# Feed-forward by Strassen's seven block products, inner channels in four groups

### What is the reference?

```python
# x: (4, 4096, 2048) fp32; 16 query heads, 4 key/value heads of 128; hidden size 8192
def attn(x, wq, wk, wv, wo):
    q, k, v = (x @ wq), (x @ wk), (x @ wv)          # split into heads
    q, k = rms_norm(rope(q)), rms_norm(rope(k))
    probs = softmax(causal(q @ k.T / sqrt(128)))
    return (probs @ v) @ wo
def ffn(x, w_gate, w_up, w_down):                   # (8192, 2048) twice, (2048, 8192)
    gate = einsum('bsd,hd->bsh', x, w_gate)
    up = einsum('bsd,hd->bsh', x, w_up)
    return einsum('bsh,dh->bsd', silu(gate) * up, w_down)
x = x + attn(layernorm(x), wq, wk, wv, wo)
x = x + ffn(layernorm(x), w_gate, w_up, w_down)
```

### Which lines change?

The feed-forward's matrices are cut into 2x2 blocks: output rows in two, inner channels in two, and the 1024 tokens in two of 512. Of each such product seven block products are computed in place of eight. Their operands are blocks and sums or differences of blocks. Weights come 1 MB at a time (`raw`, three buffers, of which two blocks are overwritten by differences, and `scomb`, two buffers, for three sums); token sums stand in `xt` and inside `xa`. The hidden channels run in four groups of 16 chunks (NP = 8 pairs): 8 gate and 8 up units, then 8 down units, each of 7 products of 8 matmuls, in six PSUM banks, so 192 units in all. The gated values are written straight as the seven operands of the down product (`gt`, seven slots for each pair). A down unit adds its part to the partial outputs of two output tiles: those of units 0 to 3 stay in SBUF over the groups (`fr`), those of units 4 to 7 are fetched from the DRAM scratch and parked there again in every group (`fs`, two buffers). The second half's layer norm runs in four parts of 256 tokens in the gate and up units of the first half, and its result goes through a DRAM scratch. PSUM results are combined by ScalarE (copies), GpSimd (two additions in a gate or up unit, four in a down unit) and VectorE. The core of the diff:

```diff
+NRAW = 3
+NG = 4
+NP = HC // NG // 2
...
+        funits = []
+        for b in range(2):
+            for g in range(NG):
+                for i in range(NP):
+                    funits += [(b, g, "G", i), (b, g, "U", i)]
+                for i in range(DK // 2):
+                    funits.append((b, g, "D", i))
...
+        def weight_sums(e, k):
+            e.wait_ge(d_rw[k % NRAW], 32 * (k // NRAW + 1))
+            if k >= 2:
+                e.wait_ge(t_p, 7 * (k - 1))
+            w, s = raw[k % NRAW], scomb[k % 2]
+            two = [[4096, 128], [2048, 2], [1, 1024]]
+            v_chain.mark(e.tensor_tensor(A(s, 0, [[3072, 128], [1024, 2], [1, 1024]]), A(w, 0, two), A(w, 1024, two),
+                                         ALU.add))
+            e.tensor_tensor(s[:, 2048:3072], w[:, 0:1024], w[:, 3072:4096], ALU.add)
+            e.wait_ge(v_ch, v_chain.n)
+            mid = A(w, 1024, [[4096, 128], [1024, 2], [1, 1024]])
+            e.tensor_tensor(mid, mid, A(w, 3072, [[4096, 128], [-3072, 2], [1, 1024]]),
+                            ALU.subtract).then_inc(v_sc, 1)
...
+        def token_sums(e, q):
+            blk2 = [[DK * 1024, 128], [8192, 2], [1024, 2], [1, 512]]
+            at = 2 * q * 1024
+            e.tensor_tensor(A(xt, 4096 + 2 * q * 512, [[12288, 128], [4096, 2], [512, 2], [1, 512]]),
+                            A(xa, at, blk2), A(xa, at + 512, blk2), ALU.add)
+            one = [[DK * 1024, 128], [1024, 2], [1, 512]]
+            v_chain.mark(e.tensor_tensor(A(xt, 2 * q * 512, [[12288, 128], [512, 2], [1, 512]]),
+                                         A(xa, at, one), A(xa, at + 8192 + 512, one), ALU.add))
+            e.wait_ge(v_ch, v_chain.n)
+            mid = A(xa, at + 512, [[DK * 1024, 128], [7680, 2], [1024, 2], [1, 512]])
+            e.tensor_tensor(mid, mid, A(xa, at + 8704, [[DK * 1024, 128], [-8704, 2], [1024, 2], [1, 512]]),
+                            ALU.subtract).then_inc(v_xt, 1)
...
+        def sums(i):
+            return fr[i] if i < 4 else fs[i % 2]
+        def loaded(b, g, i):
+            if i < 4:
+                return d_fr[i], 32 * (b + 1)
+            return d_fl[i % 2], 32 * (2 * (NG * b + g) + (i >= 6) + 1)
+        def slot(i, n, w=1):
+            return gt[:, i * 3584 + n * 512:i * 3584 + (n + w) * 512]
...
+                    if k >= 1 and k + 2 < NF:
+                        e.wait_ge(t_p, 7 * k)
+                        for half in range(2):
+                            e.dma_start(out=raw[(k + 2) % NRAW][:, half * 2048:half * 2048 + 2048],
+                                        in_=weight_piece(k + 2, half)).then_inc(d_rw[(k + 2) % NRAW], 16)
...
+                    e.wait_ge(a_sn, 3 * k + 2)
+                    diff = e.tensor_tensor(m2[:, :], m3[:, :], m2[:, :], ALU.subtract)
+                    if kind == "D":
+                        n = down_no(b, g, i)
+                        f = sums(i)
+                        diff.then_inc(p_ch, 1)
+                        e.wait_ge(p_ch, 2 * n + 1)
+                        e.wait_ge(a_sn, 3 * k + 3)
+                        e.tensor_tensor(mc[:, :], mc[:, :], m2[:, :], ALU.add).then_inc(p_ch, 1)
+                        e.wait_ge(loaded(b, g, i)[0], loaded(b, g, i)[1])
+                        e.tensor_tensor(m2[:, :], m2[:, :], f[:, 1536:2048], ALU.add).then_inc(p_g, 1)
+                        e.wait_ge(p_ch, 2 * n + 2)
+                        e.tensor_tensor(mc[:, :], mc[:, :], f[:, 0:512], ALU.add).then_inc(p_c, 1)
...
+                def weights(k, m, i):
+                    w, s = raw[k % NRAW], scomb[k % 2]
+                    at = {1: (s, 2048), 2: (s, 1024), 3: (w, 0), 4: (w, 3072), 5: (s, 0), 6: (w, 2048),
+                          7: (w, 1024)}[m]
+                    return at[0][:, at[1] + i * 128:at[1] + i * 128 + 128]
+                def moving(kind, m, i):
+                    if kind == "D":
+                        return slot(i, {1: 2, 2: 0, 3: 3, 4: 4, 5: 1, 6: 5, 7: 6}[m])
+                    if m in (1, 6, 7):
+                        at = {1: 0, 6: 4096, 7: 8192}[m] + i * 512
+                        return xt[:, at:at + 512]
+                    at = {2: 0, 3: 512, 4: 8192, 5: 8192 + 512}[m] + i * 1024
+                    return xa[:, at:at + 512]
+                def product(k, m, lo=0, hi=8):
+                    kind = funits[k][2]
+                    x = xbank(k) + {3: 0, 5: 0, 2: 1, 4: 1, 7: 1, 1: 2, 6: 2}[m]
+                    for i in range(lo, hi):
+                        mm = e.matmul(bank(x), weights(k, m, i), moving(kind, m, i),
+                                      start=m in (1, 2, 3) and i == 0, stop=i == 7,
+                                      skip_group_check=m > 3)
+                    if hi == 8:
+                        mm.then_inc(t_p, 1)
...
-                        for dk in range(DK):
-                            for half in range(2):
-                                mm = e.matmul(bank(base + 2 * part + half),
-                                              fring[f % RING][:, dk * 128:dk * 128 + 128],
-                                              xa[:, dk * 1024 + half * 512:dk * 1024 + half * 512 + 512],
-                                              start=dk == 0, stop=dk == DK - 1)
...
+                    x = xbank(k)
+                    e.wait_ge(t_p, 7 * k + 1)
+                    if k:
+                        e.wait_ge(p_g, k)
+                    e.activation(m3[:, :], bank(x), AF.Copy).then_inc(a_sn, 1)
+                    e.wait_ge(t_p, 7 * k + 2)
+                    if k:
+                        e.wait_ge(v_m2, k)
+                    e.activation(m2[:, :], bank(x + 1), AF.Copy).then_inc(a_sn, 1)
+                    e.wait_ge(t_p, 7 * k + 3)
+                    if k:
+                        e.wait_ge(v_c, k)
+                    e.activation(mc[:, :], bank(x + 2), AF.Copy).then_inc(a_sn, 1)
+                    if kind == "G":
+                        q = fs[0]
+                        if i == 0 and k:
+                            e.wait_ge(d_fs[0], 64 * (NG * b + g))
+                        e.wait_ge(t_p, 7 * k + 4)
+                        e.activation(q[:, 1024:1536], bank(x + 1), AF.Silu).then_inc(a_q, 1)
+                        e.wait_ge(t_p, 7 * k + 5)
+                        e.activation(q[:, 512:1024], bank(x), AF.Silu).then_inc(a_q, 1)
+                        e.wait_ge(v_m2, k + 1)
+                        e.activation(q[:, 1536:2048], q[:, 1536:2048], AF.Silu).then_inc(a_q, 1)
+                        e.wait_ge(v_c, k + 1)
+                        e.activation(q[:, 0:512], q[:, 0:512], AF.Silu).then_inc(a_q, 1)
...
+                    if kind == "G":
+                        n = pair_no(b, g, i)
+                        e.wait_ge(t_p, 7 * k + 5)
+                        e.wait_ge(p_c, k + 1)
+                        e.wait_ge(a_q, 4 * n + 2)
+                        tt(mc[:, :], mc[:, :], bank(x), ALU.subtract).then_inc(v_x, 1)
+                        e.wait_ge(t_p, 7 * k + 6)
+                        e.wait_ge(p_g, k + 1)
+                        tt(q[:, 1536:2048], bank(x + 2), m2[:, :], ALU.add).then_inc(v_m2, 1)
+                        e.wait_ge(t_p, 7 * k + 7)
+                        e.wait_ge(v_x, k + 1)
+                        tt(q[:, 0:512], bank(x + 1), mc[:, :], ALU.add).then_inc(v_c, 1)
+                    elif kind == "U":
+                        n = pair_no(b, g, i)
+                        if b == 0 and i == 5:
+                            e.wait_ge(d_xn, 16 * (g + 1))
...
+                        tt(slot(i, 6), bank(x + 1), q[:, 1024:1536], ALU.mult).then_inc(v_b21, 1)
+                        e.wait_ge(t_p, 7 * k + 5)
+                        e.wait_ge(a_q, 4 * n + 2)
+                        tt(slot(i, 5), bank(x), q[:, 512:1024], ALU.mult)
+                        e.wait_ge(p_c, k + 1)
+                        tt(mc[:, :], mc[:, :], bank(x), ALU.subtract).then_inc(v_x, 1)
+                        e.wait_ge(t_p, 7 * k + 6)
+                        e.wait_ge(p_g, k + 1)
+                        ch.mark(tt(m2[:, :], bank(x + 2), m2[:, :], ALU.add))
+                        e.wait_ge(v_ch, ch.n)
+                        e.wait_ge(a_q, 4 * n + 3)
+                        tt(slot(i, 1), m2[:, :], q[:, 1536:2048], ALU.mult).then_inc(v_m2, 1)
+                        e.wait_ge(v_m2, k + 1)
+                        tt(slot(i, 3), slot(i, 5), slot(i, 1), ALU.subtract).then_inc(v_t3, 1)
+                        e.wait_ge(t_p, 7 * k + 7)
+                        ch.mark(tt(mc[:, :], bank(x + 1), mc[:, :], ALU.add))
+                        e.wait_ge(v_ch, ch.n)
+                        e.wait_ge(a_q, 4 * n + 4)
+                        tt(slot(i, 0), mc[:, :], q[:, 0:512], ALU.mult).then_inc(v_c, 1)
+                        e.wait_ge(v_c, k + 1)
+                        tt(slot(i, 2), slot(i, 0), slot(i, 1), ALU.add).then_inc(v_gt, 1)
```

(204 more changed lines are left out.)

207 lines of the change are left out of this document (92 added, 115 removed).

### What did one profiled run look like?

The page is one execution under the profiler, slowest core; times in us unless marked ns, Lnnn a source line. Parts: engine busy times, 40 slices in busy tenths (PEclk is TensorE's granted clock), DMA queues, the critical chain, the costliest instruction groups (busy, mean ns, idle before and its releaser), DMA issues.

```text
span 4373.2 us, 52108 instructions; the slowest of 8 cores (4341.9 to 4373.2 us)
## 1 busy us (share of the span) xinstructions
PE 4146.6 (95%) x19920; PEld 1826.1 (42%) x19920; DVE 932.2 (21%) x1478; ACT 1051.5 (24%) x1244; POOL 472.5 (11%) x707
## 2 busy tenths in 40 slices
PE   6797889988999898999999999999999999999999
PEld 2343334433433333444444444444444444444444
DVE  4467244515332331000000000013000000000000
ACT  3345354546677750000000000010000000000000
POOL 3123001300120000000000001000000000000000
PEclk8899878999999999999999999999999999999999
DMA  8123722881262056555555558666555555556664
GB/s 145 20 39 72 144 55 30 134 155 15 41 100 59 20 111 131 77 76 76 76 77 77 77 85 140 113 111 114 76 76 77 77 77 76 76 76 110 112 113 89
DMA packets 124924, 372.59 MB, mean 85 GB/s; under 512 B 13072, under 2 KB 21392, under 8 KB 124304
## 3 DMA queue, kind: packets, MB, share of 16 engines
q0 software_dynamic: 91504, 297.83, 46.8%
q1 hardware_dynamic: 33184, 71.42, 4.8%
HBM read 633.44 MB, written 33.55 MB: 153 GB/s over the span
## 4 chain that ended last, share of the span: by engine, by line
PE 61%; DVE 0%; issue 0%; DVEq 0%
PE ps L1311 40%; PE ps L1344 20%; PE ps L1327 0%; PE ps L1322 0%; DVE fop L1419 0%; DVEq L1418 0%; DVEq L1417 0%
## 5 line engine op out<-in xcount | busy, mean ns | idle before, releaser
L1311 PE MATMUL ps<-xa,fring 128*128 128x512 bf16 x8192 | 1770.1, 379 | 6.1 <-PEq L793 4.3
L1311 PEld LDWEIGHTS ps<-xa,fring 128*128 128x128 bf16 x8192 | 801.9, 98 | 974.4 <-issue 9.2
L1344 PE MATMUL ps<-gated,fring 128*128 128x512 bf16 x4096 | 887.0, 379 | 0.0
L953 ACT ACTIVATE probs<-ps 128x1024 bf16<-128x1024 f32 (+1 forms) x576 | 544.7, 950 | 413.0 <-PE ps L874 408.5
L1344 PEld LDWEIGHTS ps<-gated,fring 128*128 128x128 bf16 x4096 | 400.8, 98 | 483.3
L1368 ACT ACTIVATE sil<-ps 128x1024 f32<-128x1024 f32 x128 | 131.1, 1024 | 1609.0 <-PE ps L1311 1609.0
L1413 DVE TENSOR_TENSOR gated<-ps,sil 128x1024 bf16<-128x1024 f32 x128 | 156.8, 1225 | 1619.1 <-PE ps L1311 1619.1
L903 PE MATMUL ps<-probs,vT 128*128 128x512 bf16 (+7 forms) x1280 | 338.5, 356 | 47.6 <-DVE yc L1054 39.8
L874 PE MATMUL ps<-qy,kT 128*128 128x512 bf16 (+7 forms) x1280 | 339.2, 356 | 13.4 <-ACT probs L953 11.2
L858 PE MATMUL ps<-xa,ring 128*128 128x512 bf16 x1152 | 287.3, 391 | 7.6 <-DVE xa L1135 7.4
L858 PE MATMUL ps<-qy,ring 128*128 128x512 bf16 x1024 | 275.8, 388 | 16.0 <-DVE op L1129 16.0
(11 more groups left out here) (98 smaller groups left out, 1872.1 us busy)
## 6 DMA issues: line engine op xcount, KB each, us to landing
fring<-wg POOLq DMA_DIRECT2D x128, 512.0 KB, 6.2
fring<-wu POOLq DMA_DIRECT2D x128, 512.0 KB, 6.2
fring<-wd POOLq DMA_DIRECT2D x128, 512.0 KB, 6.8
ring<-wo POOLq DMA_DIRECT2D x64, 512.0 KB, 7.1
ring<-wq POOLq DMA_DIRECT2D x48, 512.0 KB, 6.2
op<-xo SPq DMA_DIRECT2D x64, 256.0 KB, 5.2
scr_o<-op SPq DMA_DIRECT2D x64, 256.0 KB, 6.6
fop<-scr_o SPq DMA_DIRECT2D x32, 512.0 KB, 6.6
```

The source lines that it names most:

```text
L953: e.activation(probs[st.n % NPROB][:, 0:st.ncol], ps[:, (k % 2) * 1024:(k % 2) * 1024 + st.ncol], AF.Exp, scale=SCALE).then_inc(a_ex, 1)
L1311: mm = e.matmul(bank(base + 2 * part + half), fring[f % RING][:, dk * 128:dk * 128 + 128], xa[:, dk * 1024 + half * 512:dk * 1024 + half * ...
L1344: mm = e.matmul(bank(base + half), fring[f % RING][:, c * 128:c * 128 + 128], gated[:, hc * 1024 + half * 512:hc * 1024 + half * 512 + 512 ...
```

### What were the times without the change?

| | |
|---|---|
| time, median of 3 | 4360.33 us (4360.14 to 4362.6) |
| the profiled execution, span of its slowest core | 4373.2 us |
| shortest to longest span of the eight cores in it | 4341.9 to 4373.2 us |
| TensorE matmuls busy | 4146.6 us (95%) |
| VectorE, ScalarE, GpSimd busy | 932.2, 1051.5, 472.5 us |
| feed-forward matmuls (L1311, L1344) | 8192 and 4096, of 512 columns each |
| DMA moved by the core's queues | 372.59 MB, mean 85 GB/s |
| landing of a 512 KB weight piece, from its issue | 6.2 to 6.8 us |

### What happened to the run time?

The kernel now needs 6.5% less time.

The changed kernel takes 4078.26 us (median of 4, 4075.5 to 4087.48) against 4361.47 us for the kernel before beside it (4360.14 to 4368.71): ratio 0.9354, 95% interval 0.9337 to 0.9371, 283 us less.

What follows compares the result with a forecast made beforehand. The feed-forward was taken as bound by TensorE issue alone. 4360 - 332 (matmuls) + 15 (sums and copies) + 68 (transfers) + 7 (last stores) = 4118 us; predicted 4115 us, range 4045 to 4190.

Steps and rivals of the forecast that it cites:

- the matmul count: Feed-forward on TensorE: 12288 matmuls fall to 10752, 1536 x 0.216 = 332 us less.
- Sums and copies on VectorE, ScalarE and GpSimd: Added work off TensorE in the feed-forward units must fit in 12.1 us a unit; holds up TensorE little, 15 us allowed.
- The transfers: Last four units of each down phase: 9.4 MB takes 57 us, not 48; 8.5 us lost per phase, 68 for eight.
- estimated ceiling of 166 GB/s: DMA in the down phases: share 0.68 at 113 GB/s makes about 166 GB/s the limit, against 195 GB/s asked.
- this wait: Down units: a fetch must wait for the whole park of the same buffer; no time of its own given.
- The last stores: End of the kernel: the last stores end about 7 us later than before.
- The way to slower: Weight loads, sums and PSUM copies stretch 192 units from 12.1 to 14 us: 365 us lost, 4393 us; slower 0.05.

### Why was the prediction right, and where it was off?

The prediction was 4115 us, range 4045 to 4190, with 0.94 for faster. The kernel took 4078.26 us against 4361.47: right in direction and inside the range, 37 us too high.

**The main cause of the gain is the matmul count.** Seven block products take 10752 matmuls of 512 columns in place of 12288. The prediction priced the 1536 fewer at 0.216 us each, 332 us. The kernel before with one eighth of its feed-forward matmuls left out, and nothing else changed, had a feed-forward of 2342.8 us in place of 2674.3: 331.5 us. The reverse: the changed kernel with eight of a unit's matmuls run twice, so that it has the old count, ended 0.6% above the kernel before (ratio 1.0064, 1.0013 to 1.0114). This step held. It could be read from the trace of the kernel before, whose chain of waits in the feed-forward was matmuls alone but for a few us, at one interval and the full granted clock.

**Sums and copies on VectorE, ScalarE and GpSimd.** The prediction allowed 15 us, since VectorE's work for a gate and an up unit fits together into the 24.2 us that their matmuls take. With nearly all of the weight loads that run beside the down units removed, the changed kernel's feed-forward came to 2349.3 us, 6.5 us above the 2342.8 of seven eighths of the old matmuls; 5.7 of them are eight short waits for a ScalarE copy at the start of a down phase. The step held; its size was 8 us too large. One of its sums was wrong: the 5120 elements of a unit's weight sums, at 1.22 us for each 1024, make 6.1 us and not 5.8. Both are high: the three bf16 operations took 1.22, 0.69 and 1.22 us when nothing disturbed them. A little of this term hides in the next one: with whole weight loads, token sums and late weight sums on VectorE held TensorE up for 1 to 6 us on each core, at the end of the first half, and this went away with the thin loads. The Trainium skill, "VectorE: DVE Perf Modes" (Side-by-side: where the cycles go), has about 1224 ns for a 2048-element bf16 operation in its doubled mode; the trace agrees with 1215 ns.

**The transfers: this term was mis-sized.** The prediction took 68 us, from an estimated ceiling of 166 GB/s for the DMA, which it got by scaling a busy share of 0.68 at 113 GB/s up to 1. What whole weight loads cost beside the down units was 2386.5 - 2349.3 = 37.2 us in the median core, for the stalls vanish when these loads are cut to 1/16. They stood in at most seven of the eight phases, for the last one, with no group's weights to load behind it, had none. The ceiling is not there: in the very stretch of a stall the changed kernel's DMA engines moved 200 to 400 GB/s in slices of 1.25 us, and stood idle in others. What limits is a round trip in series beside these loads. The sums of down unit 4 are parked in DRAM (11.7 us), then those of unit 6 are fetched into the same buffer (about 13 us), 25 us in all, where TensorE leaves 20.7 us before its seventh product needs the addition. With those weight loads cut to 1/16 the park took 5 to 6 us and nothing stalled; with the parks left out in six of eight phases and whole loads, 27 us of the feed-forward's time went. Fetching each half of the buffer as soon as that half was parked gained nothing (2383.1 us), since the halves landed within about 1 us of each other; so how much of the 25 us is the series and how much the bytes beside it stays open. The prediction named this wait, but in a side sentence and with no time of its own, and priced bytes per stretch in its place; the landings in the kernel before, 6.2 to 6.8 us for a 512 KB piece, taken one after another for two pieces in each direction, make an estimate of 25 to 27 us against 21.

**The stall's own price.** About a third of the 37 us isn't waiting: the slowest core waited 30.7 us behind fetched sums in total, the median core about 25, and behind most of these waits, of 2 to 6 us, the matmuls ran for some us at a granted clock of 0.50 (1.2 GHz), 0.43 us apart. That was 24 us in the median core, which cost it 12. The prediction had no term for this.

**The last stores**, taken as 7 us, cost about 1 us: from the last addition's end to the end of the span it is 4.3 us, where it was 3.0. They are part of the 6.5 us above.

**The way to slower**, each of the feed-forward's 192 units of 56 matmuls stretched from 12.1 to 14 us by the loads, sums and copies, did not come: 13 gate and up units of a group run as 751 matmuls, with the first of the down unit behind them, in 162.10 us without a break, and VectorE was busy for 54% of the span.

Sum, for the feed-forward of the median core: -331.5 + 6.5 + 37.2 = -287.8 us; measured 2674.3 to 2386.5. Between the two kernels' times it is -283 us, since the slowest core of an execution is one on which the stalls (2383.1 to 2395.9 us) and the attention part both came out long.

### What carries over to other kernels?

Where the chain of waits is matmuls alone at a steady interval, a rewrite that takes matmuls away is worth their count times that interval, and work on other engines is free as long as it fits into the unit. Whatever is then fetched into a buffer that must be stored first is a round trip in series: compare both landings, each as it is beside the other traffic, with the time until the first reader, and not bytes with a mean bandwidth. Here the short stalls of TensorE cost about half as much again at the lower clock, so a few microseconds of slack are worth more than they seem.

### What did the runs show of the hardware that was not expected?

**How much a core's DMA engines can move.** The changed kernel with the weight loads beside its down units cut to 1/16 (core 3, window 1940 to 1990 us, 40 slices of 1.25 us: busy tenths, then GB/s; then median landings of a park and of a fetch, in us):

```profile
DMA  2300000000699068920099600596419982000008
GB/s 21 31 0 0 0 0 0 0 0 0 164 355 361 12 128 269 354 95 0 1 304 341 246 0 0 146 354 174 179 3 270 228 290 100 0 0 0 0 0 49
...
scr_o<-fs SPq DMA_DIRECT2D x8, 512.0 KB, 4.9
fs<-scr_o SPq DMA_DIRECT2D x4, 512.0 KB, 5.3
```

The engines reach 355 and 361 GB/s, so a share of 0.68 at 113 GB/s was no sign of a ceiling of 166. The Trainium skill, "DMA: Bandwidth & Descriptors" (Specifications), gives about 358 GB/s as the HBM limit of a core. These slices agree, but the changed kernel with whole loads has one of 415 GB/s (core 6, the same window), so over 1.25 us the trace stands above that figure.

**Two-input bf16 operations of VectorE and additions of GpSimd stretch each other.** Changed kernel, a down unit in which they don't overlap and then a gate unit in which they do:

```profile
1928.66 0.69 DVE L846 TENSOR_TENSOR scomb<-raw 128x1024 bf16<-128x1024 bf16 x1
1929.26 1.22 DVE L849 TENSOR_TENSOR raw<-raw 128x2048 bf16<-128x2048 bf16 x1
...
1931.09 1.26 POOL L1397 TENSOR_TENSOR m<-m,m 128x512 f32<-128x512 f32 x1 [2.71 <-ACT m L1513]
```

```profile
1772.70 1.22 DVE L844 TENSOR_TENSOR scomb<-raw 128x2048 bf16<-128x2048 bf16 x1
1773.13 1.92 POOL L1397 TENSOR_TENSOR m<-m,m 128x512 f32<-128x512 f32 x1 [2.69 <-ACT m L1513]
1773.84 1.75 DVE L846 TENSOR_TENSOR scomb<-raw 128x1024 bf16<-128x1024 bf16 x1
1775.25 1.47 POOL L1413 TENSOR_TENSOR mc<-mc,m 128x512 f32<-128x512 f32 x1 [0.20 <-POOL m L1397]
1775.52 2.28 DVE L849 TENSOR_TENSOR raw<-raw 128x2048 bf16<-128x2048 bf16 x1
```

The same operations take 0.69 and 1.22 us alone and 1.75 and 2.28 us where they start beside a running GpSimd addition, about 1.06 us more each time, while the addition goes from 1.26 to 1.92 us. The operation that was already running when the addition began (L844) kept its 1.22 us. In the gate and up units it cost nothing, as VectorE had the time to spare; in the late sums at the end of the first half such stretched operations (2.28 us) stood before an addition that TensorE waited for. That the two share something is read from the overlap and was not tested by a run of its own.
